# Building the first 96 edge tiles' sums from count matrices on TensorE instead of gathered rows

## The diff under test

The first 96 tiles (6 bodies) of layers 1 and 2 are no longer gathered, so each of these two passes has 43 rounds of the old kind where it had 49; the last pass keeps its 49. For each of the 96 tiles VectorE builds two one-hots: a narrow one of 128 columns from the low 7 bits of the source (plain comparison), and a wide one (49 x 4 x width columns, keyed by the high bits, relation and relative node, times the edge's weight). TensorE multiplies the two, in halves, into a matrix of weighted counts; ScalarE copies each half into ARENA. For a batch of 12 or 16 tiles TensorE then sums 49 products of node rows already in SBUF (X in layer 1, ACC's first half in layer 2) with the counts, multiplies by the four relation matrices, and VectorE adds the result to ACC tile by tile. The width is 3 for tiles 48 to 95 (4 batches of 12) and 2 for tiles 0 to 47 (3 batches of 16); each batch is spread over the 20 supertiles of 5 rounds, so the work occupies 35 of the 43 rounds. To make room, the relation products share one PSUM bank instead of two, the table stages share others, layer 1's table goes through ACC, X is reloaded late in layer 1, and the first pair of node blocks is finished in the 17th place. The general path for other edge distributions is carried along and isn't taken here.

```diff
+HEAD_BODIES = 6
+HEAD_TILES = HEAD_BODIES * BODY_TILES
+PHASES = ((3, 12, 4, HEAD_TILES // 2), (2, 16, 3, 0))
+BATCH_ROUNDS = 5
+BATCH_SLOTS = BATCH_ROUNDS * BODY
+BUILD_SLOTS = 11
+SUM_SLOTS = 7
+HEAD_COLS = max(batch * R * width for width, batch, _, _ in PHASES)
+P_HEAD = 256
+SWAP = 16
...
+ROUNDS = FAST_BODIES - HEAD_BODIES
+FIRST_STAGE = LAG - HEAD_BODIES
+HI = NODE_STS
+IOTAS = HI * R * PHASES[0][0]
...
-        B_UP, B_TR, B_TAB = 2, 3, 4
-        B_ROOT, B_FIN = 6, 6
-        B_PROD = (5, 7)
+        B_UP, B_TR, B_TAB = 2, 3, 2
+        B_ROOT, B_FIN = 3, 6
+        B_PROD = 5
+        B_PIECE = (4, 6)
+        B_HEAD = 7
...
+                begin, tiles, batches = 0, 0, 0
+                for width, batch, count, tile in PHASES:
+                    with e.Fori(0, count) as m:
+                        for rr in range(BATCH_ROUNDS):
+                            i = m * BATCH_ROUNDS + (begin + rr)
+                            at = body(i, True)
+                            for s in range(BODY):
+                                at(s)
+                                if head is not None:
+                                    head(rr * BODY + s, width, batch, m * batch + tiles, m * batch + tile,
+                                         m + batches, i * BODY + s)
+                                if begin >= FIRST_STAGE:
+                                    stages(s, i - FIRST_STAGE, i - (FIRST_STAGE - 1), i)
+                    begin += count * BATCH_ROUNDS
+                    tiles += count * batch
+                    batches += count
+                for i in range(begin, FIRST_STAGE + SWAP + 1):
+                    q = i - FIRST_STAGE
+                    slots(i, True, (q, q + 1 if q < SWAP else 0, i))
+                with e.Fori(FIRST_STAGE + SWAP + 1, ROUNDS) as i:
+                    slots(i, True, (i - FIRST_STAGE, i - FIRST_STAGE, i))
+                after(ROUNDS, True)
...
-                with pool.Fori(0, nb) as i:
+                with pool.Fori(0, nb if n == 2 else rounds) as i:
...
+            link(nc.vector.tensor_copy(HINT[:, :], V[:, SRC, head]))
+            link(nc.vector.tensor_single_scalar(HINT[:, :], HINT[:, :], P.bit_length() - 1, ALU.arith_shift_right))
+            nc.vector.tensor_tensor(HREL[:, :], V[:, DST, head], T0B[:, head], ALU.subtract)
+            link(nc.vector.tensor_copy(HHIGH[:, :], HINT[:, :]))
+            nc.vector.scalar_tensor_tensor(HLOW[:, :], HHIGH[:, :], -float(P), V[:, SRC, head], ALU.mult, ALU.add)
+            link(nc.vector.scalar_tensor_tensor(HKEY[:, :], HHIGH[:, :], float(R), V[:, TYP, head], ALU.mult, ALU.add))
+            for width, batch, turns, tile in PHASES:
+                part = slice(tile, tile + batch * turns)
+                nc.vector.scalar_tensor_tensor(HKEY[:, part], HKEY[:, part], float(width), HREL[:, part],
+                                               ALU.mult, ALU.add)
...
+                def head(slot, width, batch, done, tile, m, k):
+                    if slot < BUILD_SLOTS:
+                        for a in range(slot, batch, BUILD_SLOTS):
+                            at = a // BUILD_SLOTS + slot * (batch // BUILD_SLOTS) + min(slot, batch % BUILD_SLOTS)
+                            t = ds(tile + at, 1)
+                            v.wait_ge(h_pc[n], (done + at) * 2 + 2)
+                            nc.vector.tensor_scalar(HLO[:, ds((done + at) % 2, 1), :].rearrange("p o f -> p (o f)"),
+                                                    IOTA[:, 0:P], HLOW[:, t], None, ALU.is_equal)
+                            nc.vector.tensor_scalar(
+                                HOT_KEY[:, ds((done + at) % 2, 1), 0:HI * R * width].rearrange("p o f -> p (o f)"),
+                                IOTA[:, 0:HI * R * width], HKEY[:, t], V[:, EW, t], ALU.is_equal, ALU.mult
+                            ).then_inc(h_oh[n], 1)
+                    if slot == BATCH_SLOTS - 1:
+                        v.wait_ge(h_pr[n], m + 1)
+                        v.wait_ge(add_done[n], k + 3)
+                        for a in range(batch):
+                            if a % ST_TILES == 0:
+                                v.load(offs, T0I[0:1, ds(tile + (2 * ST_TILES + a), ST_TILES)])
+                            acc = ACC[:, n, ds(window_at(a % ST_TILES), width)]
+                            v.wait_ge(h_add[n], done + a)
+                            nc.vector.tensor_tensor(acc, acc, PS[:, B_HEAD, P_HEAD + a * width:P_HEAD + (a + 1) * width],
+                                                    ALU.add).then_inc(h_add[n], 1)
+                        v.wait_ge(h_add[n], done + batch)
...
+                def head(slot, width, batch, done, tile, m, k):
+                    cols = HI * R * width // 2
+                    slab = ARENA[:, 0:batch * 2 * cols].rearrange("p (a c) -> p a c", a=batch)
+                    if slot < BUILD_SLOTS:
+                        if slot == 0:
+                            act.wait_ge(h_sum[n], m + 1)
+                        for a in range(slot, batch, BUILD_SLOTS):
+                            at = a // BUILD_SLOTS + slot * (batch // BUILD_SLOTS) + min(slot, batch % BUILD_SLOTS)
+                            for half in range(2):
+                                act.wait_ge(h_pc[n], (done + at) * 2 + (half + 5))
+                                nc.scalar.activation(slab[:, at, half * cols:(half + 1) * cols],
+                                                     PS[:, B_PIECE[half], 0:cols], ACT.Copy).then_inc(h_ev[n], 1)
+                    if slot == BUILD_SLOTS + SUM_SLOTS:
+                        act.wait_ge(h_sum[n], m + 2)
+                        nc.scalar.activation(HSUM[:, 0:batch * R * width], PS[:, B_HEAD, 0:batch * R * width], ACT.Copy
+                                             ).then_inc(h_sc[n], 1)
...
-                pe.wait_ge(add_done[n], k + 2)
+                pe.wait_ge(add_done[n], k + 3)
...
+                def head(slot, width, batch, done, tile, m, k):
+                    half_cols = HI * R * width // 2
+                    group = R * width
+                    slab = ARENA[:, 0:batch * 2 * half_cols].rearrange("p (a c) -> p a c", a=batch)
+                    if slot < BUILD_SLOTS:
+                        for a in range(slot, batch, BUILD_SLOTS):
+                            at = a // BUILD_SLOTS + slot * (batch // BUILD_SLOTS) + min(slot, batch % BUILD_SLOTS)
+                            pe.wait_ge(h_oh[n], done + (at + 1))
+                            ring = ds((done + at) % 2, 1)
+                            for half in range(2):
+                                pe.wait_ge(h_ev[n], (done + at) * 2 + (half + 1))
+                                nc.tensor.matmul(PS[:, B_PIECE[half], 0:half_cols],
+                                                 HLO[:, ring, :].rearrange("p o f -> p (o f)"),
+                                                 HOT_KEY[:, ring, half * half_cols:(half + 1) * half_cols
+                                                         ].rearrange("p o f -> p (o f)"),
+                                                 start=True, stop=True).then_inc(h_pc[n], 1)
+                    elif slot < BUILD_SLOTS + SUM_SLOTS:
+                        if slot == BUILD_SLOTS:
+                            pe.wait_ge(h_ev[n], (done + batch) * 2 + 2)
+                            pe.wait_ge(h_add[n], done)
+                        each = HI // SUM_SLOTS
+                        for hi in range((slot - BUILD_SLOTS) * each, (slot - BUILD_SLOTS + 1) * each):
+                            rows = X[:, hi, :] if n == 0 else ACC[:, 0, hi * P:(hi + 1) * P]
+                            last = nc.tensor.matmul(PS[:, B_HEAD, 0:batch * group], rows,
+                                                    slab[:, :, hi * group:(hi + 1) * group],
+                                                    start=hi == 0, stop=hi == HI - 1)
+                        if slot == BUILD_SLOTS + SUM_SLOTS - 1:
+                            last.then_inc(h_sum[n], 1)
+                    elif slot == BUILD_SLOTS + SUM_SLOTS:
+                        pe.wait_ge(h_sc[n], m + 1)
+                        sums = HSUM[:, 0:batch * group].rearrange("p (a r w) -> p r a w", r=R, w=width)
+                        for r in range(R):
+                            last = nc.tensor.matmul(PS[:, B_HEAD, P_HEAD:P_HEAD + batch * width],
+                                                    WREL[:, n, r * F:(r + 1) * F], sums[:, r],
+                                                    start=r == 0, stop=r == R - 1)
+                        last.then_inc(h_pr[n], 1)
```

More of the change, by code:

```diff
@@ L118, in build @@
         HALVES = sb("HALVES", [P, 2, PAIR_COLS])
-        WORK = sb("WORK", [P, 2, ST_TILES, R * WINDOW])
+        ARENA = sb("ARENA", [P, 7 * 1024])
+        WORK = ARENA[:, 0:4096].rearrange("p (s v c) -> p s v c", s=2, v=ST_TILES)
+        HLO = sb("HLO", [P, 2, P])
+        HOT_KEY = sb("HOT_KEY", [P, 2, IOTAS])
+        HSUM = sb("HSUM", [P, HEAD_COLS])
```

(115 more changed lines are left out.)

146 lines of the change are left out of this document (89 added, 57 removed).

## The program it belongs to

```python
def rgcn(x, src, dst, edge_type, ew, W, root, bias):
    xj = x[src]
    m = 0
    for r in range(4):
        m = m + (edge_type == r)[:, None] * (xj @ W[r])
    return segment_sum(m * ew[:, None], dst, 6250) + x @ root + bias

h = relu(layernorm(x))
x = x + rgcn(relu(rgcn(h, ..., W1, root1, b1)), ..., W2, root2, b2)
h = relu(layernorm(x))
x = x + irreps_conv(h, src, dst, edge_attr_4, edge_attr_10, ...)
```

## Baseline

| | before |
|---|---|
| time, median of 3 | 3064.19 us |
| profiled execution, its own time | 3065.26 us |
| its span | 3063.4 us |
| PE (TensorE matmul) busy | 2264.9 us, 74% |
| POOL (GpSimd) busy | 2246.0 us, 73% |
| DVE (VectorE) busy | 1603.5 us, 52% |
| ACT (ScalarE) busy | 806.3 us, 26% |
| chain of waits, POOL's share | 38%, and 30% "issue" |
| mean granted TensorE clock | 0.816 |

### One profiled run, no edit

One profiled execution on the slowest core, in us unless ns is written; L12 is line 12 of the kernel. 1 busy time (PEld: TensorE's weight loads), 2 busy tenths in 40 slices (PEclk: granted clock), 3 DMA queues, 4 the chain that ended last, 5 costly groups with the idle time before them and its releaser, 6 DMA issues.

```text
span 3063.4 us, 51607 instructions
## 1 busy us (share of the span) xinstructions
PE 2264.9 (74%) x12074; PEld 1844.8 (60%) x12074; DVE 1603.5 (52%) x5614; ACT 806.3 (26%) x2266; POOL 2246.0 (73%) x2374
## 2 busy tenths in 40 slices
PE   3667666776776666776666676659888888999997
PEld 2555555555555455655556666656666666767766
DVE  6433333333443333333345555537777777777776
ACT  4111111111111111111112222224444444444443
POOL 3777777777777677777777777757777777777775
PEclk9877777777778777777787777768999999998998
DMA  8311111122222111111112222212221122112113
GB/s 223 97 52 52 53 52 53 56 57 59 59 59 60 50 52 52 52 52 52 53 54 59 59 58 59 59 41 58 56 56 57 56 57 57 56 57 57 56 57 84
DMA packets 118480, 187.67 MB, mean 61 GB/s; under 512 B 42282, under 2 KB 76152, under 8 KB 118378
## 3 DMA queue, kind: packets, MB, share of 16 engines
q0 software_dynamic: 76176, 157.97, 18.3%
q1 hardware_dynamic: 42282, 29.47, 3.3%
HBM read 174.11 MB, written 17.26 MB: 62 GB/s over the span
## 4 chain that ended last, share of the span: by engine, by line
POOL 38%; issue 30%; PE 16%; DMA 8%; DVE 3%; ACT 3%; DVEq 1%; POOLq 1%; ACTq 1%; SPq 0%
POOL GT L518 38%; DMA GT<-table_h,STAGE 5%; PE PS L1231 5%; PE PS L1154 3%; PE PS L1138 3%; DMA GT<-table_y,STAGE 2%; PE PS L1197 1%; PE PS L1202 1%; DVE ACC L754 1%; PE PS L1119 1%; ACT STAGE L970 1%; DVEq L749 0%; DVE WORK L859 0%; PE PS L1124 0%; PE PS L1085 0%
## 5 line engine op out<-in xcount | busy, mean ns | idle before, releaser
L518 POOL DMA_INDIRECT GT<-table_h,STAGE x1568 | 1486.1, 948 | 513.2 <-issue 467.8
L1154 PE MATMUL PS<-OH,GT 128*128 128x128 f32 x3136 | 809.9, 371 | 465.5 <-DMA GT<-table_h,STAGE 440.8
L1154 PEld LDWEIGHTS PS<-OH,GT 128*128 128x128 f32 x3136 | 601.2, 249 | 637.0 <-DMA GT<-table_h,STAGE 448.2
L518 POOL DMA_INDIRECT GT<-table_y,STAGE x784 | 739.9, 944 | 249.8 <-issue 229.8
L754 DVE TENSOR_TENSOR ACC<-ACC,PS 128x32 f32 x1584 | 299.1, 189 | 945.9 <-PE PS L1138 752.4
L1001 ACT ACTIVATE SS<-PS 128x512 f32<-128x512 f32 x392 | 234.1, 597 | 1592.4 <-PE PS L1154 1590.4
L1138 PE MATMUL PS<-SS,WREL 128*128 128x128 f32 x3152 | 602.8, 355 | 4.4 <-ACT SS L1001 4.3
L1138 PEld LDWEIGHTS PS<-SS,WREL 128*128 128x128 f32 x3152 | 562.5, 267 | 7.9 <-ACT SS L1001 7.6
L1231 PE MATMUL PS<-OH,WORK 128*128 128x128 f32 x3136 | 444.7, 301 | 99.7 <-DVE WORK L862 99.7
L1231 PEld LDWEIGHTS PS<-OH,WORK 128*128 128x128 f32 x3136 | 410.8, 211 | 126.9 <-DVE WORK L862 126.1
L803 DVE TENSOR_SCALAR OH<-IOTA,V 128x128 f32<-128x128 f32 x1568 | 444.1, 358 | 48.8 <-issue 45.2
(11 more groups left out here) (112 smaller groups left out, 881.7 us busy)
## 6 DMA issues: line engine op xcount, KB each, us to landing
GT<-table_h,STAGE POOLq DMA_INDIRECT x1568, 2.5
GT<-table_y,STAGE POOLq DMA_INDIRECT x784, 2.4
basis_t<-in_basis SPq DMA_DIRECT2D x1, 4000.0 KB
EA<-basis_t SPq DMA_DIRECT2D x200, 20.0 KB
table_h<-TB SPq DMA_DIRECT2D x25, 128.0 KB, 1.9
table_y<-TB SPq DMA_DIRECT2D x25, 128.0 KB, 2.0
out_x<-X SPq DMA_DIRECT2D x1, 2944.0 KB
X<-in_x SPq DMA_DIRECT2D x3, 768.0 KB, 12.5
```

Source lines behind the costliest of these rows:

```text
L518: pool.indirect_dma_start(out=GT[:, s * ST_TILES + j, :], out_offset=None, in_=table, in_offset=IDX(ap=STAGE[:, s, j:j + 1], axis=0)).then ...
L1154: last = nc.tensor.matmul(PS[:, B_OUT + s % 2, j * P:(j + 1) * P], rows, OH[:, s % 2, j, :], start=True, stop=True)
```

## Measured

Faster: a run takes 6.3% less time than it did.

The changed kernel took 2871.84 us (median of 4 runs, 2870.17 to 2874.03) against 3064.03 us before: a ratio of 0.9373, 95% interval 0.9357 to 0.939, or 192 us less. That lies inside the forecast's range and 42 us above its point.

What follows compares the result with a forecast made beforehand. GpSimd's gathers were taken to bound the kernel where the change acts: 3064 - 240 (192 gathers at 1.25 us) + 6 (setup, shared banks, late reload) = 2830 us, 7.6% faster, 8 times in 10 between 2812 and 2900.

Steps and rivals of the forecast that it cites:

- the case that some of the new work overruns: TensorE's supertiles with head work: part of them overruns, more likely than all; held by the range's upper half, to 2900 us.
- GpSimd bounds, and every gather removed is on the path: Layers 1 and 2: 192 gathers removed at 1.25 us each save 240 us, GpSimd getting no new work.
- The new TensorE work fits beside the gathers: TensorE, layers 1 and 2: old and new matmuls take 3.8 to 5.0 us a supertile, just under GpSimd's 5.0.
- The clock helped as forecast: TensorE in layers 1 and 2: old matmuls cost 3.1 us a supertile at clock 0.76, less at 0.95.
- VectorE is only 39% busy, so its part fits: VectorE in layers 1 and 2: new work of roughly 1 us a head tile fits beside the gathers.
- The indices staged three supertiles ahead absorb the uneven slots: GpSimd's lead in layers 1 and 2: staged indices cover supertiles of uneven length; no separate cost given.
- Keys, shared banks and late reload give back some 6 us: Keys' setup, shared PSUM banks in the last two pairs' stages, late reload of X: may add some 6 us.
- the 2824 us of the sum: Whole kernel: time before, 3064 us, less 240 us for removed gathers, before the 6 us given back.
- A one-hot on VectorE does not slow GpSimd, so the wide one will not either: Gathers beside VectorE's one-hots: one stayed at 0.94 us, so the wide one-hot should not slow GpSimd.
- The strongest way to end slower: TensorE, stopping in order at exchanges, needs 6.1 us for each of 280 head-work supertiles: 3132 us; slower overall 0.04.

## Afterwards

### Why the prediction was nearly right, and where the 42 us went

**The main cause.** The kernel got 192 us faster because GpSimd, whose indirect DMAs (gathers) set the pace of layers 1 and 2 at one per 1.25 us, has 192 fewer to issue, and nothing else was allowed to become much slower than it. With the new work on the first 96 tiles left out and the relation products back in two PSUM banks, the kernel took 2828.83 us against 3065.05 us: 236 us less, where 192 x 1.25 = 240 us were forecast. That is the gain; the rest is what was paid for it. The forecast was 2830 us and the kernel took 2871.84 us, in the upper part of the range, where the forecast had put the case that some of the new work overruns.

**GpSimd bounds, and every gather removed is on the path: right.** The gather took 950 ns after and 948 before, and layer 1 ran 80 gathers per 100 us with the new work beside it.

**The new TensorE work fits beside the gathers: right.** The estimate was 1.3 us for the two halves of a width-3 tile's count matrix and 0.3 us for a summing matmul. Two halves back to back took 1.16 us at one place and 118.2 / 96 = 1.23 us on average, and 147 summing matmuls 39.5 us, 0.27 us each. For a supertile (four tiles, 5.0 us of gathers) 3.8 to 5.0 us of TensorE were forecast; from 300 to 400 us it was busy 75.56 us for 20 supertiles, 3.8 us each. The clock helped as forecast: from 300 to 400 us it was granted at 0.76 of full speed in the kernel without the new work and at 0.95 with it, so TensorE was busy 67.9 us in the one and 75.6 us in the other for half as many matmuls again. Over layers 1 and 2 as a whole the relation product fell from 0.38 to 0.31 us. The Trainium skill ("TensorE: Matmul & The Clock Gate", "Part 1: The HAM clock gate") says that the throttled state is the default and that activity releases it; these two stretches agree. Building the count matrices and summing with them cost some 6 us, and those in layer 1: with the additions to ACC left out its gathers took 873.8 us with this work and 867.5 us without, layer 2's 866.4 us and 866.9 us.

**VectorE is only 39% busy, so its part fits: the step that failed most.** The forecast counted its work (roughly 1 us a tile) and not where it lies. The sums of a batch are added in one go in front of the next supertile's one-hots: 12 or 16 dependent additions of 2 or 3 columns, 4 to 6 us, plus a turn of the loop of 3 us. TensorE waited up to 8.9 us at such a place. With these additions alone left out the kernel took 2851.18 us, 21 us less. VectorE was busy with all of them for only 30 us, half of it in layer 1, where they cost nothing. That the cost comes from their standing in one row is read from the timeline; no run spread them out.

**The indices staged three supertiles ahead absorb the uneven slots: held in layer 1, failed in layer 2.** In layer 1 the gathers took 872.0 us with the additions and 873.8 us without; in layer 2, 884.0 us with and 866.4 us without. The likely reason is that the stages that make the last pass's table leave TensorE too little time to catch up. From 1340 to 1820 us it waited 92 us for what ScalarE prepares for these stages, and only 18 us for layer 1's stages from 400 to 900 us. No run took these stages away.

**Keys, shared banks and late reload give back some 6 us: the mis-sized term.** The term named the keys' setup, the table stages' banks and the reload of X, and left out that the relation products of all supertiles now share one bank. Without the new work on the first 96 tiles the kernel still took 2844.67 us, 21 us over the 2824 us of the sum. The single bank for the relation products is 16 of them: with two banks again the kernel went to 2828.83 us. With one bank TensorE waited 37.6 us in all for VectorE's additions before a product. Layer 2's gathers took 5.7 us longer, and VectorE's last one-hots came after GpSimd had begun to clear ACC behind layer 2, and stood still until it was done (10.8 us for four one-hots that take 1.1 us). In the kernel before they were through 2 us ahead of it. In the changed kernel a tensor_scalar of the statistics is what is caught, for 10.04 us instead of 0.17; with the clearing left out the kernel took 2863.97 us, 8 us less. What is left of the term with two banks, 2828.83 - 2824 = 5 us, is close to the 6 forecast; no row stood behind the 6, so the agreement is partly luck.

**A one-hot on VectorE does not slow GpSimd, so the wide one will not either: right as put, and blind in the other direction.** Gathers stayed at 950 ns beside one-hots of 588 columns; the forecast never asked what a long instruction of GpSimd does to VectorE.

**The strongest way to end slower,** 6.1 us for each of 280 supertiles, did not come near: GpSimd fell clearly behind its cadence only in layer 2, around the batch ends, and even there a stretch of 100 us held 72 gathers, 5.6 us a supertile.

In all, 2824 + 5 (rest of the rearrangement) + 16 (single bank, mostly through the clearing) + 6.5 (building and summing) + 21 (additions at the batch ends) = 2872 us. The parts come from taking things away one after another, so they add up by construction, and where two of them overlap (both lateness and the bank lead into the clearing) the split between them depends on the order. The times without the new work spread over 12 us (2838.88 to 2850.71), so the 16 and the 6.5 are uncertain by several us.

### What to carry to other kernels

When work is moved onto engines that look idle, its busy time is not enough: ask, for each new piece, what stands directly behind it in that engine's order, and whether the lead of the engine that sets the pace still covers it where other stages overlap. A buffer taken from a handshake (two PSUM banks to one) can look free by busy time and be paid for at the next hand-over. Look for long GpSimd memsets near the ends of phases: a delay of 1 or 2 us elsewhere can push a VectorE tensor_scalar into them and turn into 10.

### What the runs showed of the hardware that was not expected

- While GpSimd cleared ACC (10.7 us), VectorE's tensor_scalars between SBUF operands stood still to the end of it. It was so in the changed kernel and in all four traced variants that kept the relation products in one bank and had the clearing. A scalar_tensor_tensor between SBUF operands stood still with one of them (9.91 us). The tensor_tensors did not: those that added PSUM to SBUF ran at 0.19 us beside the clearing in the kernel before, and two with both inputs in SBUF at 0.16 us in the changed one. The Trainium skill ("SBUF — State Buffer", "Who interferes with whom") says that a tensor_scalar can run in a mode that takes the port pair shared with GpSimd, and that whoever issues first has it for the whole instruction while the other fully blocks. The trace of the changed kernel agrees: the memset began at 1822.28 us and the tensor_scalar at 1822.87. Two things went further here. With the edge's weight on the other one-hot the record of the held tensor_scalar begins 0.4 us ahead of the first memset (1825.06 and 1825.44), and it was held for 11.02 us all the same. And cut into 49 memsets without gaps, the clearing still held a VectorE instruction for 11.41 us, over all that were left.
- GpSimd's gathers, which are not such long instructions, hardly felt VectorE's one-hots of 588 columns: 950 ns on average, single ones up to 1.26 us (948 ns and 1.19 us before).
- A loop of VectorE whose body holds five rounds pauses 2.9 to 3.8 us at its turn, and with the work on the first 96 tiles left out the pause was there too (2.9 to 3.6 us). In the kernel before, with one round in the body, it was 0.6 us, and the longest such pause anywhere 1.1 us. The instruction queue fetched 107 packets where it had fetched 15. That the two belong together was not tested.
- A second operation in a tensor_scalar cost 59 ns at 128 columns, 54 ns at 392 and 56 ns at 588, so it hardly grows with the width.
